# One pair of PSUM banks for the transposed probabilities of both sequences, and the modulation rows moved ahead, in a two-layer adaLN transformer kernel

### What does this kernel compute?

```python
mod = (silu(c) @ wmod).reshape(B, 6, 1, 128)      # once per layer
sa, ca, ga, sb, cb, gb = mod                      # shift, scale, gate (two of each)
ga = sign(ga) * maximum(abs(ga), 0.25)            # gb likewise
h = layernorm(x) * (1 + ca) + sa
x = x + ga * attention(h)
h = layernorm(x) * (1 + cb) + sb
x = x + gb * ffn(h)
# layer 0 attention: causal, differential (two softmaxes per head), 8 heads of 2 x 16
# layer 0 ffn: 8 blocks, in each the column with the largest mask logit is kept
# layer 1 attention: causal, rotary, 16 heads of 64
# layer 1 ffn: two local transformer layers, 8 heads of 64, windows of 64 tokens
#   with the window before, normed and rotated q and k, then a gated GELU
def attention(h):
    q, k, v = heads(h @ W)
    p = exp(q @ k.T - rowmax) ;  return (p @ v) / rowsum(p)
```

### Which lines change?

Banks 6 and 7 now take the transposed probabilities of both streams in turn, and each stream owns three banks: 0 and 1 for the scores of the two heads, 2 for the mix and the rest. A cell's transposes are issued together once both heads' exponentials are there, and they wait for both copies of the transposes before them, whichever stream those were. The scores of cell k + 1 wait for the exponentials of cell k. The planned times are set anew (behind 36 us; a cell 4.8 us in place of 4.6 in the causal rounds, 6.2 in place of 7.2 in the local ones). With three banks, the projections' v products of layer 1 come after q and k, in banks 0 and 1; in the layer 0 ffn the next tile's first product waits for the copy of the tile before it. The modulation rows' products come ahead of the first stream's first norm transposes, and VectorE's instructions on them are put between the first stream's norm and its first cells.

```diff
-BEHIND = 35.0
+BEHIND = 36.0
-WIDE = Pace(4.6, (0.8, 1.45), 1.05, (1.6, 2.4), (2.65, 3.4), 3.8, 2.3, 3.45, 3.7)
-NARROW = Pace(7.2, (1.4, 2.1), 1.35, (2.2, 4.1), (4.2, 6.0), 6.4, 2.8, 5.95, 6.2)
+WIDE = Pace(4.8, (0.75, 1.4), (1.55, 2.35), 3.3, 3.3, 7.2)
+NARROW = Pace(6.2, (1.5, 2.2), (2.3, 4.2), 7.55, 6.2, 10.4)
...
-                self.s, self.base = s, 4 * s
+                self.s, self.base = s, 3 * s
...
             if k >= 1:
-                pe.wait_ge(st.copied.sem, st.copied.at(k, r))
+                pe.wait_ge(st.exped.sem, st.exped.at(2 * k, r))
+            if A.last(k - 2):
+                pe.wait_ge(st.x_read.sem, st.x_read.at(A.group(k - 2) + 1, r))
...
-                    pe.matmul(st.bank((k + e) % 2)[:, at:at + n], ...)
+                    pe.matmul(st.bank(e)[:, at:at + n], ...)
...
+        turn_banks, turned_by = (ps[:, 6, :], ps[:, 7, :]), []
+
-        def pe_pair_turn(pe, st, A, r, k, e):
+        def pe_pair_turn(pe, st, A, r, k):
             blocks = A.blocks(k)
-            if e == 0:
-                if k >= 1:
-                    pe.wait_ge(st.copied1.sem, st.copied1.at(k, r))
-                if A.last(k - A.late):
-                    pe.wait_ge(st.x_read.sem, st.x_read.at(A.group(k - A.late) + 1, r))
-            pe.wait_ge(st.exped.sem, st.exped.at(2 * k + e + 1, r))
-            for b, (_, at, _) in enumerate(blocks):
-                to = 64 * (len(blocks) * e + b)
-                for h in range(2):
-                    half, bank = slice(64 * h, 64 * h + 64), 2 if h else k % 2
-                    ins = pe.transpose(st.bank(bank)[:, to:to + 64], st.probs[half, 2 * (k % 2) + e, at:at + P], ident[half, half])
...
+            if turned_by:
+                other, round_, cell = turned_by.pop()
+                pe.wait_ge(other.copied.sem, other.copied.at(cell + 1, round_))
+                pe.wait_ge(other.copied1.sem, other.copied1.at(cell + 1, round_))
+            turned_by.append((st, r, k))
+            pe.wait_ge(st.exped.sem, st.exped.at(2 * k + 2, r))
+            for e in range(2):
+                for b, (_, at, _) in enumerate(blocks):
+                    to = 64 * (len(blocks) * e + b)
+                    for h in range(2):
+                        half = slice(64 * h, 64 * h + 64)
+                        ins = pe.transpose(turn_banks[h][:, to:to + 64], st.probs[half, 2 * (k % 2) + e, at:at + P], ident[half, half])
...
-                act.copy(st.turn[:, 2 * (k % 2), 0:n], st.bank(k % 2)[:, 0:n]).then_inc(st.copied.sem, 1)
+                    act.copy(st.turn[:, 2 * (k % 2), 0:n], turn_banks[0][:, 0:n]).then_inc(st.copied.sem, 1)
...
-                dve.tensor_copy(st.turn[:, 2 * (k % 2) + 1, 0:n], st.bank(2)[:, 0:n]).then_inc(st.copied1.sem, 1)
+                    dve.tensor_copy(st.turn[:, 2 * (k % 2) + 1, 0:n], turn_banks[1][:, 0:n]).then_inc(st.copied1.sem, 1)
...
         def pe_stream(pe, st):
-            yield AT["mod"]
             if st.s:
+                yield 1.5 - BEHIND
                 pe_mod_rows(pe)
...
         def dve_mod_rows(dve):
             dve.wait_ge(s_mod, 1)
...
             dve.tensor_scalar(sign, gates, 0.0, 2.0, ALU.is_ge, ALU.mult).then_inc(s_gate, 1)
+            yield 5.3 - BEHIND
             dve.wait_ge(s_gate, 1)
             dve.tensor_scalar(sign, sign, -1.0, None, ALU.add).then_inc(s_gate, 1)
+            yield 5.9 - BEHIND
             dve.wait_ge(s_gate, 2)
             dve.tensor_tensor(size, gates, sign, ALU.mult).then_inc(s_gate, 1)
-            dve.wait_ge(s_gate, 3)
             for b in range(B):
+                yield 8.9 + 0.7 * b - BEHIND
+                if b == 0:
+                    dve.wait_ge(s_gate, 3)
                 dve.scalar_tensor_tensor(modb[:, b, 0:4, :], size[:, b], 0.25, sign[:, b], ALU.max, ALU.mult).then_inc(s_gate, 1)
...
         def dve_stream(dve, st):
-            yield AT["mod"]
             if st.s:
-                dve_mod_rows(dve)
+                yield 4.7 - BEHIND
+                yield from dve_mod_rows(dve)
```

More of the change, by code:

```diff
@@ L129, in blocks @@
         return [(qt, at + u, u // P) for qt, at, n in self.items(i) for u in range(0, n, P)]
-    def valid(self, i):
-        return 0 <= i < len(self.cells)
     def last(self, i):
-        return self.valid(i) and (i + 1) % self.width == 0
+        return i >= 0 and (i + 1) % self.width == 0
     def final(self, i):
@@ L141, in group, with ends, turn, evict @@
         return i // self.width
+    def ends(self):
+        return [self.width * (g + 1) - 1 for g in range(self.groups)]
     def start(self, k):
         return self.pace.step * k
+    def turn(self, k):
+        return self.start(k) + (self.pace.turned_last if self.final(k) else self.pace.turned)
+    def evict(self, k):
+        return self.turn(k) + 0.8
+    def mix(self, k):
+        return self.turn(k) + 1.65
     def keep(self, c):
-        return self.start(c + 1) + 1.65 if self.final(c) else self.start(c + 2)
+        return self.mix(c) + 0.7
     def back(self, c):
-        return self.keep(c) + 0.65 if self.late == 2 else self.start(c + 1) + 0.5
+        if self.final(c):
+            return self.mix(c) + (1.5 if self.per == 2 else 0.5)
+        return self.start(c) + self.pace.back
+    def back_bank(self, c):
+        return 1 if self.final(c) else 0
+    def copy(self, c):
+        return self.back(c) + 0.7
     def close(self, c):
-        return self.back(c) + 1.2 if self.final(c) else self.start(c + self.late) + self.pace.closed
+        return self.back(c) + (0.7 if self.per == 2 else 1.4)
 CAUSAL = [[(3, 0, 4 * P)], [(2, 0, 3 * P), (0, 3 * P, P)], [(1, 0, 2 * P)]]
 WINDOWS = [[(t, P * t, P) for t in range(NT)]]
-WIDE = Pace(4.6, (0.8, 1.45), 1.05, (1.6, 2.4), (2.65, 3.4), 3.8, 2.3, 3.45, 3.7)
-NARROW = Pace(7.2, (1.4, 2.1), 1.35, (2.2, 4.1), (4.2, 6.0), 6.4, 2.8, 5.95, 6.2)
-PAIR0 = Pairs(CAUSAL, HEADS, 2, 2 * DH0, 2, WIDE)
-PAIR1 = Pairs(CAUSAL, HEADS // 2, 1, DH1, 1, WIDE)
-LOCAL = Pairs(WINDOWS, HEADS // 2, 1, DHW, 1, NARROW)
+WIDE = Pace(4.8, (0.75, 1.4), (1.55, 2.35), 3.3, 3.3, 7.2)
+NARROW = Pace(6.2, (1.5, 2.2), (2.3, 4.2), 7.55, 6.2, 10.4)
+PAIR0 = Pairs(CAUSAL, HEADS, 2, 2 * DH0, WIDE)
+PAIR1 = Pairs(CAUSAL, HEADS // 2, 1, DH1, WIDE)
+LOCAL = Pairs(WINDOWS, HEADS // 2, 1, DHW, NARROW)
 ROUNDS = [PAIR0, PAIR1, PAIR1, LOCAL, LOCAL]
@@ L169, in __init__ @@
     def __init__(self, pace, normed):
-        self.v = [pace * j + 0.85 for j in range(NT)]
+        self.v = [pace * j + 0.85 for j in range(NT)] if normed else [12.1, 13.7, 13.9, 15.0]
         self.mm = [pace * u for u in range(8)]
@@ L466, in pe_pair_scores @@
                     half = slice(64 * e, 64 * e + 64)
-                    pe.matmul(st.bank((k + e) % 2)[:, at:at + n], st.q[half, to_q, qt * P:(qt + 1) * P], st.k[half, tile, 0:n], start=True, stop=False)
+                    pe.matmul(st.bank(e)[:, at:at + n], st.q[half, to_q, qt * P:(qt + 1) * P], st.k[half, tile, 0:n], start=True, stop=False)
                 for h in range(2):
@@ L470, in pe_pair_scores @@
                         half, to = slice(64 * e, 64 * e + 64), at + n - P + WIN * h
-                        ins = pe.matmul(st.bank((k + e) % 2)[:, to:to + WIN], picks[h][half, :], steps[h][half, :], start=False, stop=(h == 1))
+                        ins = pe.matmul(st.bank(e)[:, to:to + WIN], picks[h][half, :], steps[h][half, :], start=False, stop=(h == 1))
                         if h and qt == A.items(k)[-1][0]:
@@ L549, in pe_pair_mix, with scores, turns, mixes @@
                         rows, v = 64 * e, st.v1[:, kt, 2 * pair + e, :]
-                    ins = pe.matmul(st.bank(3)[rows:rows + A.out, qt * P:(qt + 1) * P], v, part, start=(kt == 0), stop=(kt == qt))
+                    ins = pe.matmul(st.bank(2)[rows:rows + A.out, qt * P:(qt + 1) * P], v, part, start=(kt == 0), stop=(kt == qt))
             ins.then_inc(st.mixed.sem, 1)
         def pe_pair_attention(pe, st, A, r, at):
-            pace = A.pace
-            for k in range(len(A.cells) + A.late):
-                if A.valid(k):
+            def scores():
+                for k in range(len(A.cells)):
                     yield at + A.start(k)
                     pe_pair_scores(pe, st, A, r, k)
[L559 to L571, removed]
+            def turns():
+                for k in range(len(A.cells)):
+                    yield at + A.turn(k)
+                    pe_pair_turn(pe, st, A, r, k)
+            def mixes():
+                for k in range(len(A.cells)):
+                    yield at + A.mix(k)
+                    pe_pair_mix(pe, st, A, r, k)
+            def backs():
+                for c in A.ends():
+                    yield at + A.back(c)
+                    pe_pair_back(pe, st, A, r, c)
+            return merged(scores(), turns(), mixes(), backs())
         def pe_pair_out(pe, st, A, r, wo, bank, at):
@@ L622, in pe_project_turn @@
                     pe.wait_ge(st.gated.sem, st.gated.at(1, r))
+                if u == 0 and r >= 3:
```

(98 more changed lines are left out.)

138 lines of the change are left out of this document (67 added, 71 removed).

### What does the profiler show before the change?

The page is one execution under the profiler, slowest core; times in us unless marked ns, Lnnn a source line. Parts: engine busy times, 40 slices in busy tenths (PEclk is TensorE's granted clock), DMA queues, the critical chain, the costliest instruction groups (busy, mean ns, idle before and its releaser), DMA issues. The chain is left out here.

```text
span 827.3 us, 15896 instructions; the slowest of 8 cores (816.5 to 827.3 us)
## 1 busy us (share of the span) xinstructions
PE 650.5 (79%) x6260; PEld 424.7 (51%) x6260; DVE 487.3 (59%) x1105; ACT 383.3 (46%) x1116; POOL 167.7 (20%) x231
## 2 busy tenths in 40 slices
PE   1776888886769889899889878777768868877756
PEld 1453566665445555665655654544545535454543
DVE  2235566665796956555646677848733793863422
ACT  0332666663423335645736644446354434634421
POOL 0011111000105215015024002313210330321000
PEclk9896999998989989999999998958987977776766
DMA  8700000000000000000000000100100010010000
GB/s 239 245 1 1 1 2 2 2 2 1 1 1 0 1 2 1 2 1 2 2 1 1 2 2 1 45 1 2 45 2 1 1 44 2 2 45 1 14 2 13
DMA packets 6072, 15.20 MB, mean 18 GB/s; under 512 B 941, under 2 KB 3373, under 8 KB 5486
## 3 DMA queue, kind: packets, MB, share of 16 engines
q1 hardware_dynamic: 5998, 14.18, 6.0%
HBM read 9.99 MB, written 0.52 MB: 13 GB/s over the span
## 5 line engine op out<-in xcount | busy, mean ns | idle before, releaser
L801 ACT ACTIVATE s_probs<-ps,s_nm 128x128 f32<-128x128 f32 (+3 forms) x384 | 179.2, 477 | 100.3 <-DVE s_nm L1083 80.9
L1083 DVE TENSOR_REDUCE s_nm<-ps 128x1 f32<-128x384 f32 (+3 forms) x256 | 113.0, 483 | 81.5 <-PE ps L471 81.1
L505 PE MATMUL ps<-ident,s_probs 64*128 64x64 f32 x1536 | 95.2, 244 | 61.9 <-ACT s_probs L801 58.5
L505 PEld LDWEIGHTS ps<-ident,s_probs 64*128 64x128 f32 x1536 | 68.7, 146 | 117.6 <-issue 74.1
L467 PE MATMUL ps<-s_k,s_q 64*128 64x384 f32 (+3 forms) x512 | 105.8, 506 | 18.3 <-ACT s_turn L838 16.6
L1106 DVE COPY s_turn<-ps 128x512 f32<-128x512 f32 (+1 forms) x112 | 68.0, 608 | 57.8 <-PE ps L505 56.4
L550 PE MATMUL ps<-s_turn,s_v 128*32 128x128 f32 (+1 forms) x1280 | 92.0, 284 | 1.3 <-DVE s_turn L1106 1.1
L838 ACT COPY s_turn<-ps 128x512 f32<-128x512 f32 (+1 forms) x112 | 58.7, 525 | 68.5 <-PE ps L505 67.9
L801 ACT ACTIVATION_READ_ACCUMULATOR s_probs<-ps,s_nm 128x1 f32 x384 | 79.0, 206 | 0.0
L550 PEld LDWEIGHTS ps<-s_turn,s_v 128*32 128x32 f32 (+1 forms) x1280 | 67.3, 126 | 14.8 <-issue 9.9
L966 POOL TENSOR_TENSOR s_o<-s_turn 128x256 f32<-128x256 f32 x64 | 48.7, 783 | 84.2 <-DVE s_turn L1134 84.2
(11 more groups left out here) (163 smaller groups left out, 1007.8 us busy)
## 6 DMA issues: line engine op xcount, KB each, us to landing
s_o<-s_v SPq DMA_DIRECT2D x4, 512.0 KB, 4.4
w1qkv<-in_w1qkv_dram SPq DMA_DIRECT2D x1, 1536.0 KB, 10.9
wqkv<-in_wqkv_dram SPq DMA_DIRECT2D x1, 1536.0 KB, 14.1
s_o<-s_v SPq DMA_DIRECT2D x4, 384.0 KB, 5.7
s_o<-in_wmod_dram SPq DMA_DIRECT2D x2, 384.0 KB, 5.1
gw<-in_gw_dram SPq DMA_DIRECT2D x1, 682.0 KB, 17.0
s_k<-in_masks_dram SPq DMA_DIRECT2D x1, 544.0 KB, 7.1
s_x<-in_x_dram SPq DMA_DIRECT2D x2, 256.0 KB, 7.6
```

What stands on the lines that cost most here:

```text
L505: ins = pe.transpose(st.bank(bank)[:, to:to + 64], st.probs[half, 2 * (k % 2) + e, at:at + P], ident[half, half])
L801: ins = act.activation(st.probs[:, 2 * (k % 2) + e, at:at + width], st.bank((k + e) % 2)[:, at:at + width], ACT.Exp, bias=st.nm[:, col:col ...
L1083: ins = dve.tensor_reduce(st.nm[:, col:col + 1], st.bank((k + e) % 2)[:, at:at + n], AX.X, ALU.max, negate=True)
```

### How long did it take before?

| quantity | value |
|---|---|
| time, median of 3 runs (lowest to highest) | 828.67 us (825.5 to 829.11) |
| the profiled execution: its own time | 829.12 us |
| the profiled execution: span of its slowest core | 827.3 us (cores: 816.5 to 827.3) |
| TensorE busy (PE; PEld is its weight loads) | 650.5 us, 79% of the span |
| VectorE (DVE) / ScalarE (ACT) / GpSimd (POOL) busy | 487.3 / 383.3 / 167.7 us |
| mean granted TensorE clock of the slowest core | 0.880 |

### Faster or slower?

The changed kernel takes 773.24 us (median of 4 runs, 766.19 to 779.6), beside 828.89 us for the kernel before on the same chip.

What follows compares the result with a forecast made beforehand. The prediction took TensorE as nearly the bound in attention (busy 43.89 of 50 us in layer 0), with only its gaps to win. It summed 828.7 - 12 - 8 + 3 - 8 = about 804 us, range 782 to 828.

Steps and rivals of the forecast that it cites:

- 12 us for scores that wait no more: Attention: scores no longer wait for ScalarE's copy out of their bank, taking 12 of TensorE's 16.6 us idle before scores.
- 8 for earlier exponentials: Attention: earlier scores bring maxima and exponentials earlier, taking 8 of the 58.5 us that transposes wait for exponentials.
- 8 for the modulation rows: First stream's start: VectorE's row instructions move into gaps around its k copies, closing a 9.4 us gap; 8 us counted.
- 3 for longer chains: Outside the time when both streams are in attention: longer chains with three banks add 3 us.
- gaps for all that attention can give back: Layer 0 attention: TensorE is busy 43.89 of 50 us, nearly the bound, so attention can return only TensorE's gaps.
- I count nothing: Shared banks, both streams in attention: waiting for the other stream's copies costs nothing, as ScalarE copies before the exponentials needed next.
- The strongest way to the other side: Attention's 112 cells: transposes held for the second exponential idle TensorE about 0.3 us each, 34 us, ending at 838 us.

### Why was the prediction right in direction and too small in size?

**The main cause.** The changed kernel is 60 us faster because the scores of the next cell no longer stand behind the copy of this cell's transposes, in the causal rounds and, with a new order, in the local layers. Put back in the causal rounds alone, that wait costs 55 us (823 us against 768); the local layers' old order with the same wait costs 26 us (ratio 0.959 against 0.928). Moving the modulation rows gives 8 to 15 us more. Against these stands the rest of the change (shared banks, three own banks, joint transposes, causal paces): with the causal wait, the old local order and the rows' old place put back together the kernel took 867 us, 35 us more than the kernel before. So 35 - 55 - 26 - 8 = -54, near the 60 that were measured. These prices hold among the new banks and paces; the new order was not tried without the new banks.

**Direction.** Faster was given 0.78, and that was right. The sum gave 12 us for scores that wait no more, 8 for earlier exponentials and 8 for the modulation rows, less 3 for longer chains: these 25 us were too small, and the time of 773 us lies below the range of 782 to 828.

**The failed step: the local layers had no term.** The prediction read TensorE's load in layer 0 attention, where it is busy 44 of 50 us, took gaps for all that attention can give back, and counted nothing of its own for the two local layers. These gave 36.5 of the 62.9 us between two like cores, nearly all that the sum fell short by. There the next cell's scores even came to stand ahead of this cell's transposes. With the old order put back these layers took 268 us in place of 237. Of the 31 us, 13 are idle time and 18 are the same products at a lower clock level: with unused products put into the wait, the kernel's own products held TensorE 173 us again in place of 192. So gaps were not all there was to give: between the like cores TensorE's idle time fell by 19 us and its busy time by 44. Of the 58.5 us that the transposes waited for exponentials, of which the prediction counted 8, some 22.7 us lay in the local layers, and 3.7 are left there.

**A second failed step: "I count 12 of the 16.6 us".** The prediction took the 16.6 us that TensorE stood idle before the causal scores, until ScalarE's copy came, as the most that this wait could be worth. Put back, the wait costs 55 us. Where every engine hands a cell on, a late score makes the maximum late as well, and that shows as a wait of another group: VectorE's wait for the causal scores was 81.1 us before, 45.3 after, and 96.2 with the causal wait put back.

**Where it came near by luck.** For attention the sum had 12 + 8 us, and layer 0 and layer 1 attention together became 23.6 us shorter (12.7 and 10.9). But with the causal wait put back these two stages take 53 us more than in the changed kernel, and 29.5 us more than in the kernel before. A gain of 53 us and a cost of 29.5 us, neither of which the sum had, left the 24.

**"I count nothing" for the other stream's copies.** The wait itself is not seen: in the changed kernel exponentials end 29.9 of the 30.2 us that TensorE stands idle before transposes. But the rest of the change is not free, as the 35 us show. The joint issue is 6 to 12 us of them (below). The layer 0 ffn, where one bank now serves what two did, is 9 us: the second stream's took 63.0 us in place of 54.1, and the 3 us counted for longer chains with three banks were too few. How the rest divides between the three own banks, the paces and the coupling of the streams stays open.

**The modulation rows, counted as 8 us.** With them at their old place the kernel took 777.7 us in place of 767.9, 7.5 us more by the ratios and 14.5 us between like cores, all of it where the prediction had placed it, ahead of the second stream's first norm. Right in place, and about right in size.

**The strongest way to the other side, joint transposes at 34 us.** The sign was right, the size was not: with each head's transposes waiting for their own exponentials the kernel took 760.4 us, 6 to 12 us less. The transposes then waited 14 us less and held TensorE 4.4 us longer, since 16 in a row run closer than two groups of 8. They held it 73.8 us together, 78.2 by heads and 95.2 in the kernel before; of the 21.4 us between this and the first, 6 lie in the local layers, whose clock was lower before.

**The clock, which the sum left out.** In the kernel before, TensorE's granted clock fell after idle stretches of the local layers. Windows of 3 us, core 6 (start:end, length, then busy PE, PEld, DVE, ACT, POOL, granted clock, DMA):

```profile
741.00:744.00 3.00, 2.24 (x40) 1.65 (x40) 0.75 (x2) 0.90 (x3) 0.00 (x0) 1.00 0.03 5
744.00:747.00 3.00, 0.46 (x8) 0.33 (x8) 2.11 (x14) 1.97 (x13) 1.22 (x2) 0.87 0.00 0
747.00:750.00 3.00, 1.59 (x26) 1.22 (x30) 2.66 (x10) 1.28 (x5) 0.83 (x2) 0.50 0.00 0
750.00:753.00 3.00, 3.00 (x34) 2.61 (x26) 1.29 (x2) 0.47 (x1) 1.01 (x1) 0.50 0.00 0
753.00:756.00 3.00, 3.00 (x38) 1.85 (x37) 0.69 (x1) 2.98 (x6) 0.00 (x0) 0.99 0.00 0
```

From 744 to 747 us TensorE had 0.46 us of work. In the next two windows the clock is at 0.50, the 1.2 GHz level, through 1.59 and 3.00 us of work, and then it is back at 0.99. In the changed kernel, core 2, with 1.28 to 1.98 us of work in each window and none so empty, it stays at the 2.4 GHz level:

```profile
710.00:713.00 3.00, 1.62 (x46) 1.44 (x43) 2.96 (x6) 2.63 (x13) 0.00 (x0) 1.00 0.00 0
713.00:716.00 3.00, 1.61 (x40) 1.19 (x38) 1.38 (x3) 1.37 (x6) 0.62 (x1) 1.00 0.30 93
716.00:719.00 3.00, 1.98 (x55) 1.71 (x50) 1.97 (x3) 2.20 (x11) 0.00 (x0) 1.00 0.01 3
719.00:722.00 3.00, 1.28 (x20) 0.93 (x20) 1.04 (x3) 2.03 (x10) 0.62 (x1) 1.00 0.00 0
```

The Trainium skill, "TensorE: Matmul & The Clock Gate", in its Part 1 on the clock gate, says that the throttled level is the default and that activity releases it. By that rule a lower clock is the result of waiting and not its cause, and the trace agrees: unused products put into the wait of the old local order raised the clock of the local layers from 0.84 to 0.92.

### What carries over to other kernels?

Give every stage that a change touches a term of its own: the one without a term gave over half of the gain. The price of a wait on the engine that hands on the next piece is not the idle time which that wait ends; follow the piece through the next engines and look at their waits for it (here VectorE's for scores), or take the wait away and measure. A restructuring can cost and give at once, so put back its parts one at a time, and then together: here new banks, paces and joint transposes that by themselves cost 35 us came with the end of two waits worth 81 us. Where an engine's clock follows its work, idle stretches are paid a second time in longer records, so stretches with a granted clock under 1 are worth looking at first.

### What did the runs show of the hardware?

Between two like cores TensorE's busy time for the same 6260 products went from 638.8 to 594.9 us; the clock level and the way the products are issued both have a part in it. In the timelines at a clock of 1.00, 8 transposes of 64 x 64 hold TensorE 0.46 us, and 16 in a row 0.71 us, where two groups of 8 would take 0.92 (the profile models where a product ends). Much the same busy share can go with different clocks: in the second stream's last local layer the kernel before was busy 73.86 of 99 us (from 687 us, core 6) at 0.80, the changed kernel 62.93 of 85 us (from 641 us, core 2) at 0.94; the shares are 0.75 and 0.74, for 805 products each.
